# A state-space layer rebuilt inside a two-layer decoder: operand order of the outputs, squares added ahead of their sums, angles summed by a scan

**Profile.** The page is one execution under the profiler, slowest core; times in us unless marked ns, Lnnn a source line. Parts: engine busy times, 40 slices in busy tenths (PEclk is TensorE's granted clock), DMA queues, the critical chain, the costliest instruction groups (busy, mean ns, idle before and its releaser), DMA issues. The chain is left out here.

```text
span 1133.2 us, 14278 instructions; the slowest of 8 cores (1098.6 to 1133.2 us)
## 1 busy us (share of the span) xinstructions
PE 1021.1 (90%) x5373; PEld 805.1 (71%) x5373; DVE 563.5 (50%) x1166; ACT 445.7 (39%) x704; POOL 234.3 (21%) x232
## 2 busy tenths in 40 slices
PE   5799999999999999978886779999999999985987
PEld 3577777777777777657664568878888788873865
DVE  6444444454444445423335866768667684422422
ACT  3433333333333333212316725546364461332852
POOL 0311111112211111104002222323222232200260
PEclk8777777798897777768998779999889997976998
DMA  6223234323221220004001302101010000002200
GB/s 194 86 61 91 97 102 135 110 69 90 66 81 52 63 56 19 1 32 141 1 1 64 128 33 75 52 24 38 1 38 1 1 1 1 1 1 86 71 0 10
DMA packets 33811, 61.59 MB, mean 54 GB/s; under 512 B 4544, under 2 KB 22984, under 8 KB 32200
## 3 DMA queue, kind: packets, MB, share of 16 engines
q1 hardware_dynamic: 33744, 60.69, 17.3%
HBM read 60.35 MB, written 0.33 MB: 54 GB/s over the span
## 5 line engine op out<-in xcount | busy, mean ns | idle before, releaser
L886 POOL TENSOR_TENSOR rot<-pr 128x512 f32<-128x512 f32 x64 | 83.1, 1300 | 365.4 <-DVE pr L832 364.0
L2178 POOL TENSOR_TENSOR k_kqp<-k_kqp,k_e 128x256 f32<-128x256 f32 x112 | 82.9, 761 | 272.5 <-PE bank L1757 272.5
L609 ACT ACTIVATE sq<-bank 128x512 f32<-128x512 f32 x64 | 38.1, 597 | 189.0 <-PE bank L469 189.0
L797 DVE TENSOR_TENSOR mix<-bank,dec 128x512 f32<-128x512 f32 x32 | 22.1, 692 | 144.6 <-PE bank L515 144.6
L469 PE MATMUL bank<-x_t,w_b 128*128 128x256 f32 x256 | 93.3, 543 | 0.0
L1757 PE MATMUL bank<-k_kqp,k_kq 128*128 128x128 f32 x448 | 67.5, 297 | 21.1 <-DVE k_kq L2075 13.7
L1757 PEld LDWEIGHTS bank<-k_kqp,k_kq 128*128 128x128 f32 x448 | 62.0, 206 | 33.6 <-DVE k_kq L2075 15.6
L469 PEld LDWEIGHTS bank<-x_t,w_b 128*128 128x128 f32 x256 | 71.9, 287 | 15.8 <-issue 0.5
L2023 DVE SCALAR_TENSOR_TENSOR k_conv<-k_raw,kda_taps,k_conv 128x256 f32<-128x256 f32 x144 | 76.6, 574 | 5.5 <-ACT k_conv L1898 3.7
L1797 PE MATMUL bank<-k_xm,k_ysb 128*128 128x64 f32 x384 | 74.4, 288 | 3.8 <-ACT k_ysb L1971 3.8
L1795 PE MATMUL bank<-k_ysb,k_xm 128*128 128x64 f32 x320 | 64.3, 283 | 6.9 <-ACT k_ysb L1971 6.8
(11 more groups left out here) (328 smaller groups left out, 2044.0 us busy)
## 6 DMA issues: line engine op xcount, KB each, us to landing
w_b<-in_ssm_b SPq DMA_DIRECT2D x16, 512.0 KB, 3.7
w_c<-in_ssm_c SPq DMA_DIRECT2D x16, 512.0 KB, 3.6
alphas<-ssm_alpha_rows SPq DMA_DIRECT2D x32, 256.0 KB, 6.2
kda_qkv<-in_kda_qkv SPq DMA_DIRECT2D x8, 768.0 KB, 4.6
w_th<-in_ssm_th SPq DMA_DIRECT2D x16, 256.0 KB, 6.6
kda_fg<-in_kda_fg SPq DMA_DIRECT2D x9, 256.0 KB, 5.4
arena<-in_xm_q SPq DMA_DIRECT2D x2, 1024.0 KB, 10.0
arena<-in_xm_o SPq DMA_DIRECT2D x1, 2048.0 KB, 14.1
```

The costliest lines, as they stand in the source:

```text
L609: nc.scalar.activation(sq[:, 2 * g + half, :], c.bank[:, 2 * g + half, :], ACT.Square).then_inc(s[sqs], 1)
L886: nc.gpsimd.tensor_tensor(rot[:, k % 2, g, par, :], pr[:, g, 2 * par, :], pr[:, g, 2 * par + 1, :], op).then_inc(s["rot_done"], 1)
L2178: last = nc.gpsimd.tensor_tensor(right, right, factor.broadcast_to([P, g, m]), ALU.mult)
```

**Starting point.**

- time before, median of 2: 1152.53 us (1152.35 to 1152.72)
- profiled execution: its time, span of its slowest core: 1135.06 us, 1133.2 us
- spans of the 8 cores: 1098.6 to 1133.2 us
- mean granted TensorE clock of the cores: 0.848 (slowest core) to 0.881
- busy over the span: PE, PEld, DVE, ACT, POOL: 90%, 71%, 50%, 39%, 21%
- 150 to 240 us: PE, PEld, DVE, ACT, POOL busy: 89.87, 66.20, 38.86, 29.98, 15.23 us of 90
- granted clock, 60:150, 150:240, 240:330, 330:420: 0.75, 0.79, 0.91, 0.77
- state-space layer: from the start to the first statistics of the layer norm behind it, at 505.05 us

**Computes.**

```python
xp = x @ Wx.T                       # (L, 512)
z = x @ Wz.T
Bm = rmsnorm((x @ WB.T).reshape(B_, L, H, N), Bn_w) + B_bias
Cm = rmsnorm((x @ WC.T).reshape(B_, L, H, N), Cn_w) + C_bias
dt = softplus(x @ Wdt.T); lam = sigmoid(x @ Wlam.T)
theta_cumsum = cumsum((x @ Wth.T).reshape(B_, L, H, N // 2) * dt[..., None], axis=1)
Bm, Cm = rope(Bm, theta_cumsum), rope(Cm, theta_cumsum)
alpha = exp(-dt * exp(A_log)); beta = (1 - lam) * dt * alpha; gamma = lam * dt
# per token: h = alpha h + beta B_prev x_prev + gamma B_t x_t;  y_t = C_t h
y = ys.reshape(B_, L, H * P)
return (y * silu(z)) @ Wout.T
```

**Change tried.**

- `sum_angles` and its triangle are gone. The angles are projected with states on partitions (w_th stationary), multiplied with dt rows that a DMA spreads from DRAM, and summed over time by a VectorE scan that starts anew at each head pair.
- The two halves of the squares are added on GpSimd, and TensorE sums the result; the roots of the four heads lie on four rows of 256 columns (before: two rows of 512).
- `outputs` holds x stationary (8 columns, in four column strips of 32) and moves the weighed scores; y has its values on partitions. ScalarE copies y to SBUF and four DMAs per step move it to its place.
- Only the roots of B are turned and inverted in the step. Those of C go by DMA to a tile and are inverted once at the end, spread to the rows of y by a matmul, and multiplied in there (`row_scales`, `spread_rows`, `gate_block`). The transposes of the gated y at the end are gone; the separate output class with them.
- The decays have two buffers, their scan is placed earlier, `keep_outputs` on VectorE is gone, the scaling of the bias rows is on GpSimd.

```diff
 def load_alpha(sp, k):
-    for t in range(NT):
-        sp.dma_start(alphas[:, t], alpha_d[4 * k:4 * k + 4, t].unsqueeze(0).broadcast_to([P, 4, P])
+    sp.dma_start(alphas[:].rearrange("p u t -> p (u t)"), ...
+def load_dt(sp, k):
+    for h in range(2):
+        rows = dt_d[4 * k:4 * k + 4].rearrange("(b h) t -> h b t", h=2)[h]
+        sp.dma_start(dtb[64 * h:64 * h + 64], rows.unsqueeze(0).broadcast_to([64, 2, T])
+def move_roots(sp, k):
+    sp.wait_ge(s["root_c"], k + 1)
+    sp.dma_start(roots_c[4 * k:4 * k + 4, :], root[64:68, :])
+def move_y(sp, k):
+    sp.wait_ge(s["y_kept"], k + 1)
+    at = 32 * (k % 4)
+    for u in range(4):
+        sp.dma_start(y_t[at + 8 * u:at + 8 * u + 8, k // 4, :], y_rows[32 * u:32 * u + 8, :])
...
 def angles(pe, k):
...
-    for t in range(NT):
+    for b in range(2):
         for j in range(KD):
-            last = nc.tensor.matmul(c.bank[:, 4, T * t:T * (t + 1)], c.x_t[:, j, P * t:P * (t + 1)],
-                                    w_th[k % 2][:, j].rearrange("p b n -> p (b n)"),
+            last = nc.tensor.matmul(c.bank[:, TH_BANK, T * b:T * (b + 1)], w_th[k % 2][:, j, b, :],
+                                    c.x_t[:, j, :],
-def sum_angles(pe, k):
-    pe.wait_ge(s["ang_done"], k + 1)
-    for b in range(2):
-        nc.tensor.matmul(c.bank[:, 4, T * b:T * (b + 1)], ang[:, 0, b, :], tri[:], start=b == 0, stop=False)
-        last = nc.tensor.matmul(c.bank[:, 4, T * b + P:T * (b + 1)], ang[:, 1, b, :], tri[:, 0:P],
 def sums_of_squares(pe, k, g):
-    for half in range(2):
-        pe.wait_ge(s[sqs], 2 * k + half + 1)
-        last = nc.tensor.matmul(c.bank[64 * g:64 * g + 64, 5, :], sel[:], sq[:, 2 * g + half, :],
+    pe.wait_ge(s[summed], k + 1)
+    for b in range(2):
+        last = nc.tensor.matmul(c.bank[64 * g:64 * g + 64, SSQ_BANK, 0:T], sel[:, b, :],
+                                sqs[:, T * b:T * (b + 1)], start=b == 0, stop=b == 1)
 def add_bias(pe, k, g):
...
-            last = nc.tensor.matmul(c.bank[:, 2 * g + half, T * b:T * (b + 1)], bw[at:at + 2, 2 * k + b, :],
-                                    root[at:at + 2, T * b:T * (b + 1)], start=False, stop=True,
+            mm = nc.tensor.matmul(c.bank[:, 2 * g + half, T * b:T * (b + 1)], bw[at:at + 4, 2 * k + b, :],
+                                  root[at:at + 4, :], start=False, stop=True, skip_group_check=True)
 def turn_roots(pe, k):
-    for b in range(2):
-        for t in range(NT):
-            last = nc.tensor.matmul(out, root[:, T * b + P * t:T * b + P * (t + 1)],
-                                    pick[:].rearrange("p (g h) -> p g h", g=2), start=True, stop=True)
+    for t in range(NT):
+        last = nc.tensor.matmul(c.bank[:, S_BANK + 1, RT0 + 4 * t:RT0 + 4 * t + 4],
+                                root[0:4, P * t:P * (t + 1)], c.ident[0:4, 0:4], start=True, stop=True)
-def outputs(pe, k, b):
...
-        for blk in range(NT):
-            nc.tensor.matmul(y[:, blk], mix[:, u, blk, :], xs[:, blk, u, :], start=True, stop=True)
-        last = nc.tensor.matmul(y[:, 2], off[:, u, :], xo[:, u, :], start=True, stop=True)
+def outputs(pe, k):
...
+    for blk in range(NT):
+        for u in range(4):
+            nc.tensor.matmul(c.bank[32 * u:32 * u + 8, TH_BANK, P * blk:P * (blk + 1)], xs[:, blk, u, :],
+                             mix[:, u, blk, :], start=True, stop=True)
+    for u in range(4):
+        last = nc.tensor.matmul(c.bank[32 * u:32 * u + 8, TH_BANK, T:YW], xo[:, u, :], off[:, u, :], ...
 # TensorE's loop
-            for i in range(STEPS + 1):
+            for i in range(STEPS):
+                project(pe, i, 0, 0); project(pe, i, 0, 1)
+                angles(pe, i + 1)
-                sums_of_squares(pe, i, 0)
-                sum_angles(pe, i + 1)
                 scores(pe, i - 1, 0)
+                sums_of_squares(pe, i, 0)
+                project(pe, i, 1, 0)
                 add_bias(pe, i, 0)
-                project(pe, i, 1)
-                outputs(pe, i - 1, 0)
+                project(pe, i, 1, 1)
                 scores(pe, i - 1, 1)
                 sums_of_squares(pe, i, 1)
-                outputs(pe, i - 1, 1)
+                outputs(pe, i - 1)
                 add_bias(pe, i, 1)
                 turn_roots(pe, i)
 # ScalarE's loop, the new order
+                squares(i, 0), take_root(i, 0), whole_turns(i + 1), keep_off(i - 1, 0), squares(i, 1),
+                keep_off(i - 1, 1), take_root(i, 1), keep_y(i - 1), sines(i + 1)
+def keep_y(act, k):
...
+    nc.scalar.activation(y_rows[:], c.bank[:, TH_BANK, 0:YW], ACT.Copy).then_inc(s["y_kept"], 1)
 def turn_rates(dve, k):
...
+    nc.vector.tensor_tensor(ang[:], c.bank[:, TH_BANK, :], dtb[:].rearrange("p b t -> p (b t)"), ALU.mult
+    nc.vector.tensor_tensor_scan(cum[:], reset[:], ang[:], 0.0, ALU.mult, ALU.add).then_inc(s["cum_done"], 1)
 # VectorE's loop, the new order
+                products(i - 1, 1), scale_sources(i - 1), scan_decays(i), turn_rates(i + 1), weigh(i - 1, 0),
+                fractions(i + 1), set_diagonals(i), products(i, 0), weigh(i - 1, 1)
+def add_squares(pool, k, g):
+    sqd, done = (("sq_b", "sum_b"), ("sq_c", "sum_c"))[g]
+    pool.wait_ge(s[sqd], 2 * k + 2)
+    if g:
+        pool.wait_ge(s["ssq_b"], k + 1)
+    elif k:
+        pool.wait_ge(s["ssq_c"], k)
+    nc.gpsimd.tensor_tensor(sqs[:], sq[:, 0, :], sq[:, 1, :], ALU.add).then_inc(s[done], 1)
 # GpSimd's loop, the new order
+                add_squares(k, 0), rotate(k, 0, 0), add_squares(k, 1), rotate(k, 0, 1),
+                scale_bias(k) in steps 1 to 3, rotate(k, 1, 0), rotate(k, 1, 1)
+def gate_block(dve, j):
...
+    nc.vector.tensor_tensor(y_t[:, j, :], y_t[:, j, :], c.bank[:, EX_BANKS[j], 0:YW], ALU.mult)
+    nc.vector.tensor_tensor(y_t[:, j, P:T], y_t[:, j, P:T], y_t[:, j, T:YW], ALU.add)
+    nc.vector.tensor_tensor(z[:, j, :], y_t[:, j, 0:T], z[:, j, :], ALU.mult)
```

More of the change, by code:

```diff
@@ L197, with ssm @@
 TINY = 1e-30
-def ssm(c, d, start_loads, keys, later_loads, output_loads):
+def ssm(c, d, start_loads, keys, later_loads):
     nc = c.nc
[L203 to L212, removed]
@@ new lines, in _ @@
+            load_dt(sp, 1)
+            sp.wait_ge(s["th_done"], 1)
+            load_th(sp, 2)
+            for i in range(STEPS + 1):
+                if has(i + 2):
+                    sp.wait_ge(s["b_done"], 2 * i + 2)
+                    load_b(sp, i + 2)
+                if has(i + 3):
+                    sp.wait_ge(s["th_done"], i + 2)
+                    load_th(sp, i + 3)
+                if has(i + 1):
+                    sp.wait_ge(s["scan_done"], i + 1)
+                    load_alpha(sp, i + 1)
+                if has(i + 2):
+                    sp.wait_ge(s["ang_done"], i + 2)
+                    load_dt(sp, i + 2)
+                    sp.wait_ge(s["c_done"], 2 * i + 2)
+                    load_c(sp, i + 2)
+                if 1 <= i <= len(bulk):
+                    bulk[i - 1].start(sp)
+                if has(i):
+                    move_roots(sp, i)
+                if has(i - 1):
+                    move_y(sp, i - 1)
@@ L474, in sums_of_squares, with project @@
-        def sums_of_squares(pe, k, g):
-            sqs, done = (("sq_b", "ssq_b"), ("sq_c", "ssq_c"))[g]
-            for half in range(2):
-                pe.wait_ge(s[sqs], 2 * k + half + 1)
-                last = nc.tensor.matmul(c.bank[64 * g:64 * g + 64, 5, :], sel[:], sq[:, 2 * g + half, :],
-                                        start=half == 0, stop=half == 1)
+        def project(pe, k, g, half):
+            w, loaded, done, used = ((w_b, "wb", "b_done", "prod_b"), (w_c, "wc", "c_done", "prod_c"))[g]
+            if half == 0:
+                pe.wait_ge(s[loaded + ("_even", "_odd")[k % 2]], 16 * (k // 2 + 1))
+                if k:
+                    pe.wait_ge(s[used], 4 * k)
+            for b in range(2):
+                for j in range(KD):
+                    last = nc.tensor.matmul(c.bank[:, 2 * g + half, T * b:T * (b + 1)],
+                                            w[k % 2][:, b, j, half, :], c.x_t[:, j, :],
+                                            start=b == 0 and j == 0, stop=b == 1 and j == KD - 1)
+            last.then_inc(s[done], 1)
@@ new lines, in project_z @@
+        def project_z(pe):
+            pe.wait_ge(out_loads.sem, out_loads.all_in)
+            pe.wait_ge(s["prod_b"], 4 * STEPS)
+            for half in range(2):
+                for b in range(2):
+                    j = 2 * half + b
+                    for k in range(KD):
+                        last = nc.tensor.matmul(c.bank[:, half, T * b:T * (b + 1)], wz[:, k, P * j:P * (j + 1)],
+                                                c.x_t[:, k, :], start=b == 0 and k == 0, stop=b == 1 and k == KD - 1)
+                last.then_inc(s["z_done"], 1)
@@ new lines, in spread_rows, with project_out @@
+        def spread_rows(pe, j):
+            if j == 0:
+                pe.wait_ge(s["rows_done"], 2)
```

(136 more changed lines are left out.)

425 lines of the change are left out of this document (208 added, 217 removed).

**After the run.** The edit saved 9.2% of the run time.

| | before | after |
|---|---|---|
| median over all chips | 1149.18 us (10 runs) | 1043.08 us (11 runs) |
| ratio, 95% interval | | 0.9082 (0.8996 to 0.9167) |
| range of the runs | 1132.82 to 1173.66 | 1033.24 to 1072.51 |
| profiled execution: time, span of its slowest core | 1135.06, 1133.2 | 1040.44, 1038.7 |
| state-space layer, slowest core of each | 505.1 us, clock 0.79 | 387.2 us, clock 0.86 |

The layer is told to the first statistics of the layer norm behind it. Some executions of either kernel are longer because the cores of one die run at a lower granted clock; the ratios are taken without them, and the two profiled executions of the fourth and fifth line of the table are such ones. The kernel is faster by 106 us.

What follows compares the result with a forecast made beforehand. TensorE was taken to bound the sixteen steps; 6.5 us less work a step, less 0.5 to 1 us of new wait, left 5.4 us a step, 86 us in all. Expected 1067 us, between 1040 and 1105.

Steps and rivals of the forecast that it cites:

- What bounds the kernel: Sixteen state-space steps, about 26.7 us each: TensorE sets the pace, so work leaving its queue leaves the step, barring new waits.
- The terms of the work: TensorE work removed per state-space step: together 5.8 to 8.0 us, after overlap 5.3 to 7.2, likely 6.5.
- summing two pre-added halves instead of four: Sums of squares on TensorE: adding halves on GpSimd first leaves 8 records of 256 columns, saving 2.1 us a step.
- the triangle: Matmuls that sum the angles on TensorE go whole, 8 records, saving 2.2 us a step.
- the turned roots: Turning the roots on TensorE goes from 8 records to 4 with four rows, saving 0.7 us a step.
- the outputs: With x stationary, 24 records stream 128 columns, below 1 us if strips run side by side; saves 0.8 to 3 us.
- The wait for GpSimd: Ahead of C's sums, the add queues behind B's first rotation; TensorE should wait 0.5 to 1 us per step.
- the danger: Clock falls with a denser queue, GpSimd delays both sums over 2.5 us each; step stays 27 us, 1158 us; slower 0.03.
- the forecast figure: Net gain per state-space step after the wait for GpSimd: 5.4 us, 86 us in all.
- Head and tail of the layer: Taken as even: fewer transposes at the end, but a DMA and three VectorE operations for the last block.

**Why the prediction was right, and short by a quarter.**

**The main cause.** The kernel is faster because TensorE, whose queue was full in the sixteen steps of the state-space layer, has a quarter less work in each: 17.0 us at full clock instead of 23.1. A stretch at half clock in each step, 2.6 us lost, is gone beside it. On one chip a step went from 25.7 to 20.3 us on average (core 4) and the layer from 456.6 to 384.9 us, with the kernel before at 1093.78 us and the changed one at 1019.4 us. The stages behind it are the same code; on that core the layer is 72 us shorter and the whole span 61 us (1074.7 to 1013.9), because the unchanged stages took 11 us longer, at a granted clock of 0.89 instead of 0.91. No run tells why.

**What bounds the kernel: right.** TensorE was called the pace of the steps. Three of four triangle matmuls left out of the kernel before, and nothing else, took 2.0 us off each 25.7 us step.

**The terms of the work: right in sum, mixed in size.** Read from the timelines at full clock: summing two pre-added halves instead of four takes 1.7 us off (forecast 2.1 at the slower clock of that trace), the triangle 1.5 (2.2), the turned roots 1.0 (0.7; they now run beside the bias matmuls) and the outputs 2.1 (0.8 to 3). The sum of 6.3 fits the measured 5.8 to 6.1 us (23.1 less 17.3 or 17.0); the forecast was 5.3 to 7.2. The widest term, the outputs, hung on whether the four column strips run side by side. They do: with all four heads in one strip their 24 records took 2.7 us instead of 0.8, and the kernel 1060.7 us, 0.970 of the kernel before on its chip, instead of 1019.4 us and 0.932 (part of that through the clock). The Trainium skill, "TensorE: Matmul & The Clock Gate", Part 3, section "Measured speedup vs the span model", has 2.38 times for three column tiles with 512 moving columns. The trace agrees that such tiles overlap; four of them with 128 moving columns give 2.7 / 0.8 = 3.4 here.

**The wait for GpSimd: right place, wrong size.** The prediction put 0.5 to 1 us in front of C's sums of squares, because the add queues behind the first rotation of B. At full clock it was 2.1 us (0.2 at 0.81): the rotation ahead of the add had itself waited for VectorE's products and started 0.45 us after C's squares were done, and rotation and add took 1.26 us each. With the add moved ahead of that rotation the wait was 0.5 us, the step 18.2 instead of 19.4 us, and the kernel 980.9 us, 0.895 of the kernel before on its chip. With the add taken out again it took 988.6 us, 0.904. The changed kernel, on another chip where the kernel before takes 1094 us, took 1019.4 us, 0.932: as it stands in the change, the add costs more than it saves.

**The clock: the step that failed.** The prediction counted no gain from the clock and held it for the danger: "the granted clock falls as the queue gets denser". It also took the step before as 26.7 us, from a stretch that was in part at the higher clock; over the layer core 4 had 28.4 us in that trace. The runs showed this. (a) The kernel before spent 5 of the 25.7 us of each step at 1.2 GHz (0.50); the clock fell behind 4.5 us of outputs, two-row bias matmuls and turned roots, in which TensorE reads busy throughout. That loses 2.6 us a step. In the changed kernel this recurring stretch is gone; single ones are left. Which of the rewritten matmuls ended it was not separated. (b) A denser queue did not lower the clock. With useless matmuls in the 2.1 us wait the layer took 367 to 371 us on the eight cores of one chip, against 380 to 386 without them, and the clock was 1.00 in every step where it had fallen to 0.81 for long stretches. A queue that was busy for 18.90 of 18.90 us also kept 1.00. (c) The 0.81 itself is not explained. On a chip where the kernel before never showed it in the layer, all eight cores of the changed kernel did, so the danger was real, though not through density; and on the slower chips the kernel before stood at 0.81 with TensorE busy for 29.90 of 29.90 us, so a wait is not its only cause.

**Why 106 and not 86.** On the chip where the kernel before takes 1094 us, the items cancel: 6.1 us less work, 2.6 less at half clock, against up to 2.1 of wait or, at 0.81, 3.9 lost to the clock (20.9 - 17.0). The net 5.4 us a step (25.7 to 20.3) is the forecast figure by chance, as a larger wait and two movements of the clock stand behind it; the kernel gains 74 us in all. The other chips add the rest: there the kernel before ran much of the layer at 0.81 with its half-clock stretch on top, 30.0 us a step at a mean of 0.75, while the changed kernel's step is never much above 20.9. In the first traces the mean step of core 4 went from 28.4 to 20.6 us. The layer gained 95 to 118 us, core by core, and the spans 77 to 105 us, as most cores lost some of it again in the unchanged stages (core 4: 628.2 to 642.2 us, clock 0.89 to 0.86). Head and tail of the layer, which the forecast called even, cost 4.5 us: core 4 on one chip has 5.6 us more up to the second B projection and 1.1 less behind the last.

The Trainium skill, "TensorE: Matmul & The Clock Gate", section "What's actually happening", says that the default is the throttled clock and activity releases it. For the changed kernel the trace agrees: its half-clock stretches stand among steps with 2.1 us of wait, and with the wait filled there is none. For the kernel before it does not: TensorE reads busy for 25.58 of 25.70 us and the clock fell to 0.50 in every step, and there the measurement decides. The Trainium skill, the same page, section "Seeing it yourself", tells of 13/16 of the clock once three cores of a die run dense matmuls. The level is there (0.81), but with the pause filled, TensorE busy for 18.8 of 19.4 us, eight cores ran at 1.00 for 300 us, and the kernel with the pause fell to 0.81, two cores of a die at 102 us and the other two at 286 us; the measurement decides.

**What to carry to other kernels.**

Price a full TensorE queue in full-clock microseconds and ask separately what clock each stretch gets: read the granted clock of a step in short windows, as a mean of 0.90 hid 5 us at half clock in each step here. When a helper engine takes over work of a full queue, order that engine's list by who waits for it; a wait of 2.1 us per step ate the 1.7 us saved. Put small outputs of several heads in column strips of 32, issued in turn: 0.8 us here against 2.7 in one strip.

**What the runs showed of the hardware.**

- More work in TensorE's pause made the layer faster on every core of one chip, 367 to 371 against 380 to 386 us: the full-clock step was 19.4 us with and without it, and the granted clock stayed at 1.00 instead of falling to 0.81.
- Beside TensorE's two levels (1.00 is 2.4 GHz, 0.50 is 1.2 GHz) whole stretches stood at 0.81. In the changed kernel it held for up to 163 us at a time and began within some 0.5 us in the two cores of a pair (0 and 1, 2 and 3, and so on), but not always in the whole die (cores 0 and 1 at 102 us, 2 and 3 at 286); a step that was 19.4 us at 1.00 took 20.9 us.
- A VectorE multiply of 128x64 elements, both inputs in SBUF, took 0.23 us in fourteen steps before, with GpSimd idle, and 1.22 us in the last two, where it falls under a GpSimd rotation; after, it falls under one in all sixteen steps and takes 1.28 us, about the 1.26 us of the rotation. It delays nothing that TensorE waits for. The Trainium skill, "GPSIMD Engine Reference", section "Specifications", names contention on shared SBUF interfaces for VectorE instructions with two SBUF inputs; the trace agrees. The median stands in the two rows, kernel before and after (ns min/median/max, first and last start):

```profile
L784 DVE TENSOR_TENSOR xs<-xw,rr x16: 224/226/1224, 59.4 to 438.3; 128x64 f32<-128x64 f32 x16
```

```profile
L763 DVE TENSOR_TENSOR xs<-xw,rr x16: 1273/1279/1285, 60.0 to 365.1; 128x64 f32<-128x64 f32 x16
```
